# A later output addition, and half a lot of input products between the second layer's low and high pass

## The diff under test

TensorE's second lot is parted in two. The first half of its blocks now stands between layer 1's low pass and high pass, the second half stays behind the high pass. GpSimd's addition for the output also waits until VectorE has cut the low part of the newest layer-1 state, which VectorE does in the slot after.

```diff
+            def part_of(lot, half):
+
+                return [(layer, c, g, ks[:len(ks) // 2] if half == 0 else ks[len(ks) // 2:]) for layer, c, g, ks in lot]
...
                     product_lo(1, u, range(K), range(K))
+                input_products(part_of(lots[1], 0))
+                if u is not None:
                     pe.wait_ge(lo_made[1], nth_state(1, u - 1))
                     product_hi(1, u, range(K), range(K)).then_inc(rec_done[1], 1)
-                input_products(lots[1])
+                input_products(part_of(lots[1], 1))
...
                     pool.wait_ge(x1_made, (u + 1) // 2)
+                    if u < T - 1:
+
+                        pool.wait_ge(lo_made[1], nth_state(1, u))
                     first = (u - 1) % 4
                     nc.gpsimd.tensor_tensor(outs[:, u - 1:u + 1], x1[:, u - 1:u + 1], h[1][:, first:first + 2],
                                             ALU.add).then_inc(out_made, 1)
```

## What the kernel has to compute

```python
def step0(h, z_t):                       # layer 0; Wh, Wz are halves of W
    gate = sigmoid(h @ Wh.T + z_t @ Wz.T + b)
    return tanh(h * (1 - alpha) + gate * z_t)

def step1(prev_h, xw_t):                 # layer 1; xw = x @ Wx + b
    return tanh(xw_t + prev_h @ Wh)

x = x + scan(step0, cond, x)
x = x + scan(step1, cond, x)
```

## The kernel as it stood

| what | value |
|---|---|
| time, median of 3 | 384.7 us (384.52 to 385.45) |
| the profiled execution: its time, its span on the slowest core | 383.89 us, 382.1 us |
| TensorE matmuls, weight loads: busy share of the span | 87%, 82% |
| VectorE, ScalarE, GpSimd: busy share of the span | 71%, 65%, 35% |
| granted TensorE clock of the profiled core (share of full speed) | 0.934 |
| chain that ended last: share of TensorE, of VectorE | 77%, 9% |

### Its profile

One profiled execution on the slowest core, in us unless ns is written; L12 is line 12 of the kernel. 1 busy time (PEld: TensorE's weight loads), 2 busy tenths in 40 slices (PEclk: granted clock), 3 DMA queues, 4 the chain that ended last, 5 costly groups with the idle time before them and its releaser, 6 DMA issues.

```text
span 382.1 us, 23120 instructions; the slowest of 8 cores (377.5 to 382.1 us)
## 1 busy us (share of the span) xinstructions
PE 333.2 (87%) x9947; PEld 312.9 (82%) x9947; DVE 270.7 (71%) x1231; ACT 247.3 (65%) x1178; POOL 132.0 (35%) x350
## 2 busy tenths in 40 slices
PE   0108657999999999999999999999999999999973
PEld 0003546899999999999999999999999999999873
DVE  0397567877777777777777777777777777776622
ACT  4553336677777777777777777777777777666621
POOL 2541136433333333333333333333333333333210
PEclk9999856999999999999999999999999999996665
DMA  7992000000000000000001000000000000000000
GB/s 159 321 319 86 2 0 4 2 7 31 3 33 4 33 4 32 5 32 7 31 3 34 3 33 5 31 5 32 4 32 6 24 13 12 26 3 31 5 31 27
DMA packets 5298, 14.10 MB, mean 37 GB/s; under 512 B 838, under 2 KB 1094, under 8 KB 5196
## 3 DMA queue, kind: packets, MB, share of 16 engines
q1 hardware_dynamic: 4896, 12.59, 10.4%
q10 hardware_dynamic: 300, 0.05, 0.1%
HBM read 8.44 MB, written 4.19 MB: 33 GB/s over the span
## 4 chain that ended last, share of the span: by engine, by line
PE 77%; DVE 9%; issue 6%; DMA 4%; ACT 3%; SPq 1%; POOL 1%; ACTq 0%; POOLq 0%; DVEq 0%
PE acc L301 27%; PE acc L291 24%; PE acc L274 14%; PE acc L276 7%; DMA x_in<-x 4%; PE acc L271 2%; DVE x_peak_parts L545 2%; ACT h L469 1%; DVE arg L640 1%; PE gate L237 1%; DVE h_parts L648 1%; DVE w_lo_rec L588 1%; SPq L218 1%; DVE z L627 1%; DVE w_lo_in L588 1%
## 5 line engine op out<-in xcount | busy, mean ns | idle before, releaser
L291 PE MATMUL acc<-h_parts,w_lo_rec 128*128 128x16 f16 x4096 | 160.5, 170 | 10.5 <-ACT h_parts L474 5.7
L301 PE MATMUL acc<-h_parts,w_hi_rec 128*128 128x32 f16 x4096 | 156.2, 178 | 0.7 <-DVE h_parts L648 0.6
L627 DVE TENSOR_REDUCE z<-acc 128x64 f32<-128x128 f32 (+1 forms) x381 | 93.3, 246 | 78.2 <-PE acc L301 55.7
L291 PEld LDWEIGHTS acc<-h_parts,w_lo_rec 128*128 128x128 f16 x4096 | 134.4, 97 | 17.2 <-ACT h_parts L474 7.7
L301 PEld LDWEIGHTS acc<-h_parts,w_hi_rec 128*128 128x128 f16 x4096 | 130.0, 96 | 5.0 <-DVE h_parts L648 0.8
L274 PE MATMUL acc<-x_parts,w_hi_in 128*128 128x128 f16 (+1 forms) x768 | 123.3, 247 | 0.0
L758 POOL TENSOR_TENSOR x_leaked<-h,leak 128x64 f32<-128x64 f32 x127 | 43.5, 343 | 214.2 <-DVE h_parts L648 214.0
L276 PE MATMUL acc<-x_parts,w_lo_in 128*128 128x64 f16 (+1 forms) x768 | 112.9, 209 | 0.0
L648 DVE SCALAR_TENSOR_TENSOR h_parts<-h,h_parts 128x64 f16<-128x64 f32 (+1 forms) x381 | 81.6, 241 | 7.9 <-ACT h_parts L488 4.4
L469 ACT ACTIVATE h<-arg 128x32 f32<-128x32 f32 x256 | 50.8, 228 | 41.2 <-DVE arg L640 39.8
L274 PEld LDWEIGHTS acc<-x_parts,w_hi_in 128*128 128x128 f16 x768 | 73.5, 101 | 2.8
(11 more groups left out here) (89 smaller groups left out, 167.1 us busy)
## 6 DMA issues: line engine op xcount, KB each, us to landing
out<-outs SPq DMA_DIRECT2D x15, 256.0 KB, 2.2
x_in<-x SPq DMA_DIRECT2D x7, 512.0 KB, 15.0
w_rec<-wh SPq DMA_DIRECT2D x4, 512.0 KB, 14.7
w_in<-wz SPq DMA_DIRECT2D x2, 512.0 KB, 5.8
w_in<-wx SPq DMA_DIRECT2D x2, 512.0 KB, 11.9
x_in<-x SPq DMA_DIRECT2D x2, 256.0 KB, 18.4
out<-outs SPq DMA_DIRECT2D x1, 192.0 KB, 1.9
b_rows<-b ACTq DMA_DIRECT2D x6, 2.0 KB
```

Source lines behind the costliest of these rows:

```text
L291: mm = nc.tensor.matmul(acc[:, 0, at, :], w_lo[layer][W_REC][:, k, g * P:(g + 1) * P], h_parts[layer][:, k, 0, :], start=first and step == ...
L301: mm = nc.tensor.matmul(acc[:, :, at, :], w_hi[layer][W_REC][:, k, g * P:(g + 1) * P], h_parts[layer][:, k, :, :], start=False, stop=k == ...
L627: nc.vector.tensor_reduce(z[layer][:, of(ks), :], acc(chunk), AXIS.X, ALU.add).then_inc(z_made[layer], 1)
```

## Measured

Slower: a run takes 2.5% more time than it did.

The changed kernel takes 394.84 us (median of 4 runs, 392.5 to 396.08) against 384.87 us in the same runs of the kernel before: ratio 1.025, 95% interval 1.0193 to 1.0307. It is slower by 10 us, and the interval excludes no change. The span of the profiled core is 392.0 us, before 382.1 us.

The account below looks back on a forecast made before the run. The prediction took TensorE to bound the loop. It set 9 us removed against 12 to 20 us added, nearly cancelling in slots with the addition, some 7 us lost in the others: 391.5 us, between 386 and 398 us.

Parts of the forecast that it names:

- TensorE bounds the loop: From 140 to 340 us TensorE's loads and products run almost without gap, about 2.4 us a slot; only its waits count.
- VectorE's cut of layer 1's state, slowed by GpSimd's addition beside it: Layer 1's high pass, every second slot: waiting for the 0.52 us cut costs 0.15 us, 9 us in about 60 slots.
- products in the gap: Before layer 1's high pass: input products there should also remove the 0.15 us wait for the slow cut.
- the half lot makes TensorE wait for the cuts in every slot: Before layer 0's high products: sum and cuts come later, TensorE waits 0.10 to 0.17 us in 120 slots, 12 to 20 us.
- The slack of the cuts: Between the first cut of layer 0's state (244.82 us) and TensorE's next high products (244.89 us): 0 to 0.07 us.
- the sum for the slots without the addition: Slots without GpSimd's addition: about 0.12 us of added wait stays, 60 times, some 7 us lost.
- the two parts cancel: Slots with GpSimd's addition: the wait removed and the wait added nearly cancel.
- The rival outcome: Cuts released before their recorded end, more slack, 9 us nearly whole back: about 376 us; chance of over 0.3% faster 0.12.

## Afterwards

### Why the prediction was right in direction and range, and which term was too small

The main cause: half a lot of input products in front of layer 1's high pass costs 20.3 us. With GpSimd's later addition alone the kernel took 374.53 us, and with both parts 394.84 us. The high pass ends later; VectorE sums layer 1's accumulators only then and cuts layer 0's new state behind that sum; TensorE has too little other work to cover it and waits about 0.17 us in each of the 120 slots that carry both layers. With the whole lot moved it took 415.44 us, another 20.6 us, and there the profile puts idle time in front of layer 0's high loads, 20.9 us in a stretch of 200 us, down to that cut in 74 slots. With the cuts put ahead of the sum in VectorE's order, the idle time recorded in front of the high loads fell from 9.5 to 0.5 us in such a stretch, though the time came down only to 386.18 us.

The Trainium skill, "PSUM — Partial Sum Buffer", section "Engine vs sequencer instructions", states that the queues of ScalarE, VectorE and GpSimd are strictly first in, first out. The traces agree: after the change VectorE sat idle for 0.58 us a slot in front of the sum, with the cuts behind it. In the slot shown ScalarE had rounded the first half of layer 0's state, which the first cut reads, by about 248.9 us (the first of a pair that began at 248.65 us, 0.22 us each), and that cut still began only behind the sum, at 249.27 us.

The prediction, step by step:

- That TensorE bounds the loop, so that only its waits count, held. The time moved as the slots did: 0.085 us on average in 120 slots, 10 us.
- That VectorE's cut of layer 1's state, slowed by GpSimd's addition beside it, costs TensorE 0.15 us in every second slot, 9 us in all, held: the later addition alone brought 10.7 us, and the cut fell from 0.52 to 0.21 us. The Trainium skill, "SBUF — State Buffer", section "Who interferes with whom", says that a VectorE instruction with two SBUF inputs contends with a GpSimd instruction that reads SBUF, and that one with at most one SBUF input, outside the modes that use two ports, does not. The traces agree: the cut reads two tiles in SBUF and grew by 0.31 us, while the scan, which reads one from PSUM and one from SBUF, took 0.49 us for a pair beside the addition and without it.
- That products in the gap would remove this wait as well held for the wait itself and not for the time. With the half lot alone layer 1's high pass no longer waited, but the slots with the addition stayed near 2.5 us and the kernel took 396.49 us: the slow cut also delayed VectorE's scans, and TensorE's idle time stood in front of layer 0's low products instead.
- That the half lot makes TensorE wait for the cuts in every slot, 12 to 20 us, held at its upper end: 20.3 us. The slack of the cuts, put at 0 to 0.07 us, was about nil: each half lot of 0.17 us cost 0.17 us a slot. The 0.07 us was read between the end of the first cut and TensorE's high loads (244.82 to 244.89 us); after the change, where TensorE does wait for that cut, 0.06 us lie between the two as well, so that stretch was no slack.
- The step that was too small is the sum for the slots without the addition. It put 0.12 us there, out of its own range of 0.10 to 0.17 us, 60 times, 7 us. Those slots grew from 2.33 or 2.34 us to about 2.51 us, 0.17 us, so 10 us. The slots with the addition went from 2.50 or 2.53 to 2.51 us: there the two parts cancel, as foretold. Hence 394.84 us against the predicted 391.5 us.
- The rival outcome, a gain to about 376 us, asked for slack behind the cuts. There was none; 374.53 us is what the kernel takes without the half lot.

### What to carry to other kernels

Work moved in front of a product that another engine waits for delays everything behind that wait in the other engine's order, even where it belongs to a different layer: follow the product's reader to the next instruction that TensorE itself needs, and take the slack there, not at the wait that is to be filled. Two cures for one wait need not add up, and one may be a gain that the other more than takes back, so each is to be timed by itself: the later addition alone measured -10.7 us, the half lot alone +11.3 us, both together +10 us. Reordering the reader helps only as far as the next round of waits: putting the cuts first ended TensorE's wait in front of layer 0's high products, and by the chain of waits a round of ScalarE and VectorE then held the kernel at 386 us.

### What was not expected of the hardware

The slow cut did more than delay its own reader. With half a lot in front of layer 1's high pass and the addition left where it was, TensorE's idle time in front of that pass was gone, but 0.18 us more than after the full change stood in front of layer 0's low products in the slot shown (0.24 against 0.06 us), since the cut had held up VectorE's scans behind it. Without the half lot, moving the addition by less than half a microsecond, onto the scans, brought 10.7 us, with no instruction removed.
